# Full-width matmuls in place of quadrant-packed ones in the linear attention of a fused two-layer kernel

## The chip, the cores and the metric

The kernel runs on one core of a Trainium2 chip. The metric is the device time of one execution in microseconds (us), from the first to the last instruction of the program and what lies around it. All data are float32.

## What is computed

Two transformer blocks with adaptive layer norm over `x` of shape (8, 512, 256). The change touches only the attention part of the second block ("layer 1"), which has a depth of 4. In each depth, four heads of 32 features use local attention, and the other four use a causal linear attention over buckets of 64 tokens:

```python
def causal_linear_attn(q, k, v):      # (b, h, n, e), BUCKET = 64, e = 32
    q = jax.nn.softmax(q, axis=-1)
    k = jax.nn.elu(k) + 1.0
    bq, bk, bv = (z.reshape(b, h, u, BUCKET, e) for z in (q, k, v))
    k_cum = jnp.cumsum(bk.sum(axis=-2), axis=-2)
    ctx = jnp.einsum('bhund,bhune->bhude', bk, bv)
    ctx = jnp.cumsum(ctx, axis=2)
    ctx = ctx / (k_cum[..., None] + 1e-06)
    ctx = jnp.pad(ctx, ((0, 0), (0, 0), (1, 0), (0, 0), (0, 0)))[:, :, :-1]
    out = jnp.einsum('bhund,bhude->bhune', bq, ctx)
    return out.reshape(b, h, n, e)

for i in range(DEPTH):
    x = x + self_attention(layer_norm(x, ...), ...)
    h = layer_norm(x, ...)
    x = x + (gelu(h @ W1[i] + b1[i]) @ W2[i] + b2[i])
```

## The kernel before

The program runs `opening`, `layer0`, `layer1`, `cross` and `moe` one after the other. `layer1` makes 32 turns (`TURNS`, 4 depths by 8 sequences of 512 tokens) and one more to finish. Turn g does the attention of item g and, interleaved with it, the MLP of item g - 1; there is no reordering, each engine has its instructions in the order written, and semaphores tie the engines together.

TensorE's order in a turn g > 0 is: `project` (tokens by wtok, then q and k), the turned rows for the MLP, `scores` of blocks 0 and 1, then the loop over m = 0 to 7 of `hidden(g - 1, m)`, four matmul passes of 512 columns each. Into this loop other pieces are put: `linear_turn` after m = 0, `scores` of blocks 2 and 3 after m = 2, `context` after m = 3. After the loop come `linear_out`, then `down` in four parts with `probs_turn` between them, `values` and `out_proj`. `hidden` at m >= 2 waits for gelu m - 2 of ScalarE (L1309), since it writes the same one of two PSUM banks. An f32 matmul shows in the trace as two passes, each a weight load (LDWEIGHTS, engine PEld) and a matmul (PE).

`context` (L1385) makes, for each of the first 7 buckets u, the 32 x 32 product of keys and values of each of the four heads, with a column of ones that gives the sum of the keys: 28 matmuls with 32 stationary and 33 moving columns, head j in column group j of the array. Even buckets read 64 rows (the first half of a 128-token tile), odd buckets 128 (both halves, so they hold a sum of two buckets). VectorE's `context_sum` copies the result (L1177), adds the running sums in three steps (L1181), makes the reciprocal of the key sums (L1183, L1184) and scales (L1187). `linear_out` (L1397) multiplies the turned queries by each of these: 28 matmuls of 32 rows, 32 stationary and 64 moving columns, head j in row group j and column group j.

VectorE's order in a turn is `linear_in`, `stats_x` (some turns), `linear_mid`, `masked` of blocks 0 to 3, `modulate` (some turns), `context_sum`, then statistics and norms for the next item and the copies of the turned probabilities. `stats_x` and `modulate` run in turns 0 to 6, and again in turns 26 to 31, where GpSimd's `gated` runs too. ScalarE copies the projections out of PSUM: four times 384 columns to `tok` (L1290) and once 512 to `v_linear` (L1291).

Of the kernel before, what the change touches and what calls it, by code (L numbers as in the profile page):

```python
# [44 lines left out]
        "lin_out v_chain p_chain lin_shifted lin_exped lin_inverted lin_q_ready lin_k_ready gated "  # L45
        "products_ready scored scores_read expanded weighted reduced cross_shifted cross_exped cross_probs "
        "logits_shifted logits_exped chosen finished stored expert_weights0 expert_weights1 scattered0 "
        "scattered1 scattered2 scattered3 gathered0 gathered1 gathered2 gathered3 norm_stats norm_rstd "
        "normed_rows rows_stored turned_full turned_out logits_full ranks_full hots_ready pairs_used "
        "slots_ready moe_const moe_loaded in_full in_out up_full up_out down_full down_out base_done landed0 "  # L50
        "landed1 landed2 landed3 landed4 landed5 landed6 scaled summed gated1 cleared vec_loaded proj_loaded "
        "wo_loaded bo_loaded w1_loaded w2_loaded b2_loaded zeros_ready masks_ready p_steps v_steps stats1 "
        "rstd1 norm1 turn1_full h1_gain stats2 rstd2 norm2 turn2_full h2_gain tok_full tok_out qk_full qk_out "
        "score_full score_min exped inverted probs pt_full pt_out av_full ao_out qlT_full qlT_out ctx_full "
        "ctx_ready linout_full hidden_full gelu_done w2_full w2_added op_full op_added biased_o biased_2 "
        "misc_full0 misc_full1 misc_out0 misc_out1 fixed_ready fixed_placed heads_placed least0 pt_full0 "
        "pt_out0 pt_out1 p_steps0 v_steps0 stats0 rstd0 norm0 exped0 scores_full statsf rstdf normf gated0 "
        "ga_loaded0 ga_loaded1 gb_loaded0 gb_loaded1 stats_x rstd_x modulated rows_loaded0 rows_loaded1").split()
# [810 lines left out]
TURNS = DEPTH * B  # L869
PAIR = 2 * P  # L870
# [6 lines left out]
def layer1(c, d, start):  # L877
# [3 lines left out]
    with ExitStack() as st:  # L881
# [14 lines left out]
        tok = sb("tok", [P, NT, 3 * P])  # L896
        vlin = sb("v_linear", [P, NT, 4, HD1 + 1])
# [5 lines left out]
        ctx = sb("ctx", [P, NU - 1, HD1 + 1])  # L903
        ctxn = sb("ctx_normed", [P, NU - 1, HD1])
        kcum = sb("kcum", [P, NU - 1])
        mask = sb("mask", [P, PAIR])
# [107 lines left out]
        def _(pool):  # L1014
# [3 lines left out]
            nc.gpsimd.memset(vlin[:, :, :, HD1:HD1 + 1], 1.0)  # L1018
# [3 lines left out]
                                    channel_multiplier=1).then_inc(s["masks_ready"], 1)  # L1022
# [65 lines left out]
        def _(dve):  # L1088
# [85 lines left out]

            def context_sum(g):
                dve.wait_ge(s["ctx_full"], g + 1)
                steps(nc.vector.tensor_copy(ctx[:, :, :],  # L1177
                                            V[1][:, 0:(NU - 1) * (HD1 + 1)].rearrange("p (u n) -> p u n", n=HD1 + 1)))
                for u in range(2, NU - 1, 2):
                    hi = min(u + 2, NU - 1)  # L1180
                    steps(nc.vector.tensor_tensor(ctx[:, u:hi, :], ctx[:, u:hi, :],  # L1181
                                                  ctx[:, u - 1:u, :].to_broadcast([P, hi - u, HD1 + 1]), ALU.add))
                steps(nc.vector.tensor_scalar(kcum[:, :], ctx[:, :, HD1], 1e-6, None, ALU.add))  # L1183
                steps(nc.vector.reciprocal(kcum[:, :], kcum[:, :]))  # L1184
                if g:
                    dve.wait_ge(s["linout_full"], g)
                nc.vector.tensor_tensor(ctxn[:, :, :], ctx[:, :, 0:HD1],  # L1187
                                        kcum[:, :].unsqueeze(2).to_broadcast([P, NU - 1, HD1]), ALU.mult)\
                  .then_inc(s["ctx_ready"], 1)
# [17 lines left out]
            for g in range(TURNS + 1):  # L1207
# [9 lines left out]
                if g < TURNS:  # L1217
# [6 lines left out]
                    masked(g, (0, 1))  # L1224
                    masked(g, (2, 3))
                    if g + 1 < B:
                        modulate(g + 1)
                    if last >= 0:
                        modulate(B + last)
                    context_sum(g)  # L1230
# [36 lines left out]
        def _(act):  # L1267
# [18 lines left out]
            for g in range(TURNS + 1):  # L1286
                if g < TURNS:
                    for t in range(NT):
                        act.wait_ge(s["tok_full"], 4 * g + t + 1)
                        nc.scalar.copy(tok[:, t, :], S[:, t, 0:3 * P]).then_inc(s["tok_out"], 1)  # L1290
                    nc.scalar.copy(vlin[:, :, :, 0:HD1], S[:, :, 3 * P:4 * P].rearrange("p t (h e) -> p t h e", e=HD1))\  # L1291
                      .then_inc(s["lin_out"], 1)
                    act.wait_ge(s["qk_full"], 2 * g + 1)
                    nc.scalar.mul(qT[:, :], V[0][:, :], -float(HD1) ** -0.5).then_inc(s["qk_out"], 1)
                    act.wait_ge(s["lin_shifted"], 2 * g + 1)
                    nc.scalar.activation(tok[:, :, 0:P], tok[:, :, 0:P], ACT.Exp).then_inc(s["lin_exped"], 1)
                    act.wait_ge(s["lin_shifted"], 2 * g + 2)
                    nc.scalar.activation(kneg[:, :, :], kneg[:, :, :], ACT.Exp).then_inc(s["lin_exped"], 1)
                    act.wait_ge(s["qk_full"], 2 * g + 2)
                    nc.scalar.copy(kT[:, :], V[1][:, :]).then_inc(s["qk_out"], 1)  # L1300
# [30 lines left out]
        def _(pe):  # L1331
# [49 lines left out]
            def context(g):  # L1381
                for u in range(NU - 1):
                    rows = slice(0, BUCKET if u % 2 == 0 else P)
                    for j in range(4):
                        ins = nc.tensor.matmul(V[1][32 * j:32 * j + 32, u * (HD1 + 1):(u + 1) * (HD1 + 1)],  # L1385
                                               tok[rows, u // 2, P + 32 * j:P + 32 * j + 32],
                                               vlin[rows, u // 2, j, :],
                                               start=True, stop=True, tile_position=(0, 32 * j))
                ins.then_inc(s["ctx_full"], 1)

            def linear_out(g):
                pe.wait_ge(s["ctx_ready"], g + 1)
                for u in range(NU - 1):
                    cols = slice(BUCKET * (u + 1), BUCKET * (u + 2))
                    for j in range(4):
                        rows = slice(32 * j, 32 * j + 32)
                        ins = nc.tensor.matmul(V[0][rows, cols], ctxn[rows, u, :], qlT[rows, cols], start=True,  # L1397
                                               stop=True, tile_position=(32 * j, 32 * j))
# [30 lines left out]
            def values(g):  # L1429
                pe.wait_ge(s["pt_out"], 4 * g + 3)  # L1430
                for q in range(4):
# [3 lines left out]
                    for m, key in enumerate(keys):  # L1435
                        for j in range(4):
                            ins = nc.tensor.matmul(S[32 * j:32 * j + 32, 0, q * P:(q + 1) * P],  # L1437
                                                   tok[:, key, 2 * P + 32 * j:2 * P + 32 * j + 32],
# [20 lines left out]
            for g in range(TURNS + 1):  # L1459
# [7 lines left out]
                if attn:  # L1467
                    pe.wait_ge(s["lin_out"], g + 1)
# [4 lines left out]
                for m in range(MF):  # L1473
                    if mlp:
                        hidden(g - 1, m)
                    if attn:
                        if m == 0:
                            linear_turn(g)
                        if m == 2:
                            pe.wait_ge(s["score_min"], 16 * g + 8)  # L1480
                            scores(g, (2, 3))
                        if m == 3:
                            pe.wait_ge(s["lin_k_ready"], g + 1)
                            context(g)
                if mlp:
                    pe.wait_ge(s["w2_loaded"], 16 * ((g - 1) // B + 1))
                if attn:
                    pe.wait_ge(s["qlT_out"], g + 1)
# [943 lines left out]
```

## Time and profile before

| | |
|---|---|
| median of 3 runs | 3246.29 us (3236.17 to 3246.79) |
| the profiled execution | 3246.79 us, its span 3245.0 us |
| TensorE (PE) busy | 2931.1 us, 90% of the span |
| VectorE (DVE) busy | 1657.6 us, 51% |
| ScalarE (ACT) busy | 1369.5 us, 42% |
| GpSimd (POOL) busy | 856.0 us, 26% |
| layer 1's turns | from about 762 us to 2500 us |

Each engine has its own instruction stream. The row PEclk of the page gives the granted clock of TensorE in tenths of full speed (1.0 is 2.4 GHz, 0.5 is 1.2 GHz). In a timeline row the first number is the start, the second the time to the end of the last instruction of the group; a bracket says how long the engine sat idle before it and what it waited for. As matmuls overlap, the time that a group holds TensorE is the start of the next group less its own.

### The profile page before, as it was taken

To read this page: it belongs to the slowest core of one execution; us is meant where nothing else is said; L and a number is where in the kernel's file an instruction comes from. 1 tells how busy PE (TensorE), PEld (TensorE's weight loads), DVE (VectorE), ACT (ScalarE), POOL (GpSimd) and SP (SyncE) were. 2 spreads that over 40 slices of the span, in tenths; PEclk is the share of its full clock that TensorE was granted. 3 is DMA by queue.
4 is the path that set the end of the run, shared out by engine and by line. 5 is a ranking of instruction groups with operands and counts; after the bars stand their busy time and mean duration, and the time that the engine had idled before them with its cause. 6 is when DMAs were issued, how large, how long until landed. Compare 5 with 4: busy or idle time off the path is not lost. (4 is left out here: it accounts for less than half of the span.)

```text
span 3245.0 us, 52986 instructions
## 1 busy us (share of the span) xinstructions
PE 2931.1 (90%) x20772; PEld 1994.1 (61%) x20772; DVE 1657.6 (51%) x5057; ACT 1369.5 (42%) x2997; POOL 856.0 (26%) x830
## 2 busy tenths in 40 slices
PE   5889899975999999999999999999999688879993
PEld 2566666653575757666666666666565343668882
DVE  2566777644555544444444444455554576541114
ACT  2666666632444444445454535353433211112222
POOL 1001111122333332322323233233332100115554
PEclk8999999997999999999999999999999898669996
DMA  4110011004000000000000000100000000202325
GB/s 134 18 18 18 18 18 18 14 3 160 8 4 9 6 17 28 1 1 1 16 29 1 1 1 12 32 6 6 11 6 6 10 1 1 91 24 79 73 85 176
DMA packets 65135, 93.94 MB, mean 29 GB/s; under 512 B 9931, under 2 KB 52942, under 8 KB 63848
## 3 DMA queue, kind: packets, MB, share of 16 engines
q1 hardware_dynamic: 57208, 74.24, 7.9%
q0 software_dynamic: 7680, 16.32, 2.0%
q8 instruction: 166, 2.72, 0.4%
q14 instruction: 81, 0.66, 0.1%
HBM read 59.31 MB, written 27.36 MB: 27 GB/s over the span
## 5 line engine op out<-in xcount | busy, mean ns | idle before, releaser
L1371 PE MATMUL bank<-h2T,w 128*128 128x512 f32 x1024 | 479.4, 606 | 5.1 <-ACT gT L1309 3.7
L1409 PE MATMUL bank<-w,gT 128*128 128x256 f32 x2048 | 465.9, 381 | 0.0
L1409 PEld LDWEIGHTS bank<-w,gT 128*128 128x128 f32 x2048 | 379.3, 190 | 49.7 <-issue 0.5
L1046 POOL TENSOR_TENSOR prob<-prob,rsum 128x512 f32<-128x512 f32 (+1 forms) x256 | 238.1, 951 | 589.9 <-DVE rsum L1193 589.9
L1371 PEld LDWEIGHTS bank<-h2T,w 128*128 128x128 f32 x1024 | 182.4, 190 | 224.1 <-issue 173.9
L1309 ACT ACTIVATE gT<-bank,vec 128x512 f32<-128x512 f32 x256 | 175.1, 687 | 286.0 <-PE bank L1371 284.6
L633 ACT ACTIVATE y<-y,least 128x128 f32<-128x128 f32 (+3 forms) x512 | 251.9, 554 | 50.3 <-DVE least L520 50.2
L520 DVE CUSTOM_DVE_ANT_0 y<-bank,mask 128x128 f32<-128x128 f32 (+3 forms) x512 | 223.9, 486 | 77.0 <-PE bank L726 75.5
L1199 DVE COPY probT<-bank 128x1024 f32<-128x1024 f32 (+1 forms) x128 | 139.2, 1087 | 227.4 <-PE bank L1425 227.4
L1170 DVE CUSTOM_DVE_ANT_0 prob<-bank,mask 128x256 f32<-128x256 f32 (+1 forms) x512 | 164.3, 387 | 167.3 <-PE bank L1361 167.3
L1281 ACT ACTIVATE prob<-prob,least 128x256 f32<-128x256 f32 (+1 forms) x512 | 239.6, 471 | 15.8 <-DVE least L1170 15.4
L742 PE MATMUL bank<-ident,y 128*128 128x128 f32 x1280 | 186.2, 283 | 48.2 <-DVE probT L380 33.4
L1344 PE MATMUL bank<-wtok,hT 128*128 128x512 f32 x512 | 227.3, 597 | 1.0 <-ACT hT L1272 1.0
L742 PEld LDWEIGHTS bank<-ident,y 128*128 128x128 f32 x1280 | 145.3, 144 | 111.6 <-issue 88.7
L1326 ACT COPY aoT<-bank 128x512 f32<-128x512 f32 x32 | 18.8, 587 | 370.1 <-PE bank L1437 370.1
L1344 PEld LDWEIGHTS bank<-wtok,hT 128*128 128x128 f32 x512 | 98.1, 192 | 111.5 <-issue 109.9
L380 DVE COPY probT<-bank 128x512 f32<-128x512 f32 (+1 forms) x160 | 101.3, 633 | 125.5 <-PE bank L742 125.5
L1290 ACT COPY tok<-bank 128x384 f32<-128x384 f32 x128 | 61.3, 479 | 240.7 <-PE bank L1344 240.7
L1102 DVE TENSOR_SCALAR xn<-y,mv,rstd 128x256 f32<-128x256 f32 x256 | 132.9, 581 | 52.7 <-POOL rstd L1027 52.7
L2187 DVE COPY yout<-bank 128x512 f32<-128x512 f32 x40 | 27.6, 691 | 258.4 <-PE bank L2334 240.8
L2322 PE MATMUL bank<-inT,we 128*128 128x256 f32 x640 | 146.6, 382 | 2.4 <-ACT inT L2238 2.4
L2334 PE MATMUL bank<-we,score 128*128 128x256 f32 x640 | 144.6, 379 | 0.0
(291 smaller groups left out, 5074.9 us busy)
## 6 DMA issues: line engine op xcount, KB each, us to landing
w<-in_W SPq DMA_DIRECT2D x8, 1024.0 KB, 5.5
expert_parts<-zeros SPq DMA_DIRECT2D x8, 1024.0 KB, 16.0
we<-in_we SPq DMA_DIRECT2D x16, 512.0 KB
rows<-modulation SPq DMA_DIRECT2D x40, 128.0 KB, 3.0
x<-in_x SPq DMA_DIRECT2D x8, 512.0 KB, 9.8
prob<-score SPq DMA_DIRECT2D x64, 64.0 KB, 2.4
probT<-score SPq DMA_DIRECT2D x64, 64.0 KB, 2.4
y<-expert_parts SPq DMA_DIRECT2D x8, 512.0 KB, 8.8
```

The lines of the kernel that those rows point to most:

```text
L520: nc.vector.tensor_tensor_reduce(out=prob[:, j, FROM[tile]:FROM[tile] + width], in0=S[:, j, at:at + width], in1=mask[:, T - width:T], scal ...
L633: ins = nc.scalar.activation(one, one, ACT.Exp, bias=least[:, n % 2, tile, j:j + 1], scale=-1.0)
L742: ins = nc.tensor.transpose(H[at % 2][:, col:col + P], prob[:, j0 + j, src:src + P], c.ident[:, :])
L1046: nc.gpsimd.tensor_tensor(two, two, rsum[:, at:at + 2].unsqueeze(2).to_broadcast([P, 2, width]), ALU.mult).then_inc(s["probs"], 1)
L1170: nc.vector.tensor_tensor_reduce(out=prob[:, at, from_col(q):PAIR], in0=S[:, j, off:off + width], in1=mask[:, from_col(q):PAIR], scale=1.0 ...
L1281: nc.scalar.activation(one, one, ACT.Exp, bias=least[:, at:at + 1], scale=-1.0, accum_out=sums[:, at:at + 1]).then_inc(s["exped"], 1)
L1309: nc.scalar.activation(gT[:, m, :], M[m % 2][:, :], ACT.Gelu, bias=v[:, 4 * KD + m:4 * KD + m + 1]).then_inc(s["gelu_done"], 1)
L1344: ins = nc.tensor.matmul(S[:, t, :], hT[:, k, 1 + t * P:1 + (t + 1) * P], wtok[:, k, :], start=(k == 0), stop=(k == KD - 1))
L1371: ins = nc.tensor.matmul(M[m % 2][:, :], w1[:, k, m * P:(m + 1) * P], h2T[:, k, :], start=(k == 0), stop=(k == KD - 1))
L1409: ins = nc.tensor.matmul(M[i][:, (t % 2) * D:(t % 2 + 1) * D], gT[:, m, t * P:(t + 1) * P], w2[:, m, :], start=(m == 0), stop=(m == MF - 1))
L2322: ins = nc.tensor.matmul(UP[(2 * j + i) % 4][:, (m % 2) * CHUNK_T:(m % 2 + 1) * CHUNK_T], w1[e % 2][:, k, m * P:(m + 1) * P], inT[j % 2][: ...
L2334: ins = nc.tensor.matmul(DOWN[j % 2][:, t * D:(t + 1) * D], gT[j % 2][:, k, t * P:(t + 1) * P], w2[e % 2][:, k, :], start=(k == 0), stop=( ...
```

## The change

`tok` grows to hold the values of the linear heads too, and a column of ones behind them; `v_linear` and its copy go, and the copy to `tok` moves 512 columns instead of 384. `context` makes one matmul per bucket, with 128 stationary and 129 moving columns: all four heads against all four. It is cut into three parts of 3, 3 and 1 buckets, after m = 1, m = 4 and m = 5, in banks V[1], V[0], V[1]. VectorE takes each part out with a multiplication by a mask `own` that holds ones in the 32 x 32 blocks of the diagonal and zeros elsewhere (`context_out`), and works on 129 columns per bucket where it had 33. `linear_out` makes one matmul per bucket, with the 128 x 128 block-diagonal `bd` as its stationary operand and 64 moving columns. GpSimd sets up `own` before the first turn.

```diff
@@ the list of semaphores: lin_out goes, ctx_out comes @@
@@ -867,6 +867,10 @@
 
 
 TURNS = DEPTH * B
+VL = 2 * P
+LIN = VL + P
+CTXN = P + 1
+CTXW = P + 4
 PAIR = 2 * P
 
 
@@ -893,16 +897,16 @@
         vec = sb("vec", [P, DEPTH, 8 + MF])
         qT = sb("qT1", [P, T])
         kT = sb("kT1", [P, T])
-        tok = sb("tok", [P, NT, 3 * P])
-        vlin = sb("v_linear", [P, NT, 4, HD1 + 1])
+        tok = sb("tok", [P, NT, LIN + P + 4])
         kneg = sb("kneg", [P, NT, P])
         qmax = sb("qmax", [P, NT, 4])
         qsum = sb("qsum", [P, NT, 4])
         qinv = sb("qinv", [P, NT, 4])
         qlT = sb("qlT", [P, T])
-        ctx = sb("ctx", [P, NU - 1, HD1 + 1])
-        ctxn = sb("ctx_normed", [P, NU - 1, HD1])
+        ctx = sb("ctx", [P, NU - 1, CTXN])
         kcum = sb("kcum", [P, NU - 1])
+        bd = sb("bd", [P, NU - 1, P])
+        own = sb("own", [P, 1, CTXN])
         mask = sb("mask", [P, PAIR])
         least = sb("least1", [P, 16])
         sums = sb("sums1", [P, 16])
@@ -1015,11 +1019,18 @@
             steps = Steps(pool, s["p_steps"])
             nc.gpsimd.memset(zeros[:, :], 0.0).then_inc(s["zeros_ready"], 1)
             nc.gpsimd.memset(aoT[:, 1, 0:BUCKET], 0.0)
-            nc.gpsimd.memset(vlin[:, :, :, HD1:HD1 + 1], 1.0)
+            nc.gpsimd.memset(tok[:, :, LIN + P:LIN + P + 1], 1.0)
+            nc.gpsimd.memset(own[:, :, :], 1.0)
             steps(nc.gpsimd.memset(mask[:, :], 0.0))
             cur = mask[:, P:PAIR]
             nc.gpsimd.affine_select(out=cur, in_=cur, compare_op=ALU.is_ge, fill=BIG, base=0, pattern=[[-1, P]],
-                                    channel_multiplier=1).then_inc(s["masks_ready"], 1)
+                                    channel_multiplier=1)
+            blocks = own[:, 0, 0:P].rearrange("p (h e) -> p h e", e=HD1)
+            steps(nc.gpsimd.affine_select(out=blocks, in_=blocks, compare_op=ALU.is_ge, fill=0.0, base=0,
+                                          pattern=[[-HD1, 4], [0, HD1]], channel_multiplier=1))
+            nc.gpsimd.affine_select(out=blocks, in_=blocks, compare_op=ALU.is_ge, fill=0.0, base=HD1 - 1,
+                                    pattern=[[HD1, 4], [0, HD1]], channel_multiplier=-1)\
+              .then_inc(s["masks_ready"], 1)
 
             def rstd(stats, count, done):
                 pool.wait_ge(s[stats], count)
@@ -1172,20 +1183,25 @@
                                                        scale=1.0, scalar=3e38, op0=ALU.add, op1=ALU.min,
                                                        accum_out=least[:, at:at + 1]).then_inc(s["score_min"], 1)
 
+            def context_out(g, r):
+                dve.wait_ge(s["ctx_full"], 3 * g + r + 1)
+                lo, hi = 3 * r, min(3 * r + 3, NU - 1)
+                src = V[(1, 0, 1)[r]][:, 0:(hi - lo) * CTXW].rearrange("p (u n) -> p u n", n=CTXW)[:, :, 0:CTXN]
+                nc.vector.tensor_tensor(ctx[:, lo:hi, :], src, own[:, :, :].to_broadcast([P, hi - lo, CTXN]),
+                                        ALU.mult).then_inc(s["ctx_out"], 1)
+
             def context_sum(g):
-                dve.wait_ge(s["ctx_full"], g + 1)
-                steps(nc.vector.tensor_copy(ctx[:, :, :],
-                                            V[1][:, 0:(NU - 1) * (HD1 + 1)].rearrange("p (u n) -> p u n", n=HD1 + 1)))
+                dve.wait_ge(s["ctx_out"], 3 * (g + 1))
                 for u in range(2, NU - 1, 2):
                     hi = min(u + 2, NU - 1)
                     steps(nc.vector.tensor_tensor(ctx[:, u:hi, :], ctx[:, u:hi, :],
-                                                  ctx[:, u - 1:u, :].to_broadcast([P, hi - u, HD1 + 1]), ALU.add))
-                steps(nc.vector.tensor_scalar(kcum[:, :], ctx[:, :, HD1], 1e-6, None, ALU.add))
+                                                  ctx[:, u - 1:u, :].to_broadcast([P, hi - u, CTXN]), ALU.add))
+                steps(nc.vector.tensor_scalar(kcum[:, :], ctx[:, :, P], 1e-6, None, ALU.add))
                 steps(nc.vector.reciprocal(kcum[:, :], kcum[:, :]))
                 if g:
                     dve.wait_ge(s["linout_full"], g)
-                nc.vector.tensor_tensor(ctxn[:, :, :], ctx[:, :, 0:HD1],
-                                        kcum[:, :].unsqueeze(2).to_broadcast([P, NU - 1, HD1]), ALU.mult)\
+                nc.vector.tensor_tensor(bd[:, :, :], ctx[:, :, 0:P],
+                                        kcum[:, :].unsqueeze(2).to_broadcast([P, NU - 1, P]), ALU.mult)\
                   .then_inc(s["ctx_ready"], 1)
 
             def invert(g, q):
@@ -1222,11 +1238,14 @@
                         stats_x(B + last)
                     linear_mid(g)
                     masked(g, (0, 1))
+                    context_out(g, 0)
                     masked(g, (2, 3))
                     if g + 1 < B:
                         modulate(g + 1)
                     if last >= 0:
                         modulate(B + last)
+                    context_out(g, 1)
+                    context_out(g, 2)
                     context_sum(g)
                     invert(g, 0)
                     if g + 1 < TURNS:
@@ -1287,9 +1306,7 @@
                 if g < TURNS:
                     for t in range(NT):
                         act.wait_ge(s["tok_full"], 4 * g + t + 1)
-                        nc.scalar.copy(tok[:, t, :], S[:, t, 0:3 * P]).then_inc(s["tok_out"], 1)
-                    nc.scalar.copy(vlin[:, :, :, 0:HD1], S[:, :, 3 * P:4 * P].rearrange("p t (h e) -> p t h e", e=HD1))\
-                      .then_inc(s["lin_out"], 1)
+                        nc.scalar.copy(tok[:, t, 0:LIN + P], S[:, t, :]).then_inc(s["tok_out"], 1)
                     act.wait_ge(s["qk_full"], 2 * g + 1)
                     nc.scalar.mul(qT[:, :], V[0][:, :], -float(HD1) ** -0.5).then_inc(s["qk_out"], 1)
                     act.wait_ge(s["lin_shifted"], 2 * g + 1)
@@ -1378,24 +1395,18 @@
                     ins = nc.tensor.transpose(V[0][:, r * P:(r + 1) * P], tok[:, r, 0:P], c.ident[:, :])
                 ins.then_inc(s["qlT_full"], 1)
 
-            def context(g):
-                for u in range(NU - 1):
+            def context(g, r):
+                for i, u in enumerate(range(3 * r, min(3 * r + 3, NU - 1))):
                     rows = slice(0, BUCKET if u % 2 == 0 else P)
-                    for j in range(4):
-                        ins = nc.tensor.matmul(V[1][32 * j:32 * j + 32, u * (HD1 + 1):(u + 1) * (HD1 + 1)],
-                                               tok[rows, u // 2, P + 32 * j:P + 32 * j + 32],
-                                               vlin[rows, u // 2, j, :],
-                                               start=True, stop=True, tile_position=(0, 32 * j))
+                    ins = nc.tensor.matmul(V[(1, 0, 1)[r]][:, i * CTXW:i * CTXW + CTXN], tok[rows, u // 2, P:2 * P],
+                                           tok[rows, u // 2, LIN:LIN + CTXN], start=True, stop=True)
                 ins.then_inc(s["ctx_full"], 1)
 
             def linear_out(g):
                 pe.wait_ge(s["ctx_ready"], g + 1)
                 for u in range(NU - 1):
                     cols = slice(BUCKET * (u + 1), BUCKET * (u + 2))
-                    for j in range(4):
-                        rows = slice(32 * j, 32 * j + 32)
-                        ins = nc.tensor.matmul(V[0][rows, cols], ctxn[rows, u, :], qlT[rows, cols], start=True,
-                                               stop=True, tile_position=(32 * j, 32 * j))
+                    ins = nc.tensor.matmul(V[0][:, cols], bd[:, u, :], qlT[:, cols], start=True, stop=True)
                 ins.then_inc(s["linout_full"], 1)
 
             def down(g, lo, hi):
@@ -1435,7 +1446,7 @@
                     for m, key in enumerate(keys):
                         for j in range(4):
                             ins = nc.tensor.matmul(S[32 * j:32 * j + 32, 0, q * P:(q + 1) * P],
-                                                   tok[:, key, 2 * P + 32 * j:2 * P + 32 * j + 32],
+                                                   tok[:, key, VL + 32 * j:VL + 32 * j + 32],
                                                    probT[:, q, m, j * P:(j + 1) * P],
                                                    start=(m == 0), stop=(m == len(keys) - 1),
                                                    tile_position=(0, 32 * j))
@@ -1465,7 +1476,7 @@
                     for half in range(KD):
                         turn(half, "turn2_full")
                 if attn:
-                    pe.wait_ge(s["lin_out"], g + 1)
+                    pe.wait_ge(s["tok_out"], 4 * (g + 1))
                     pe.wait_ge(s["qk_out"], 2 * (g + 1))
                     scores(g, (0, 1))
                 if mlp:
@@ -1476,16 +1487,21 @@
                     if attn:
                         if m == 0:
                             linear_turn(g)
+                        if m == 1:
+                            pe.wait_ge(s["lin_k_ready"], g + 1)
+                            context(g, 0)
                         if m == 2:
                             pe.wait_ge(s["score_min"], 16 * g + 8)
                             scores(g, (2, 3))
-                        if m == 3:
-                            pe.wait_ge(s["lin_k_ready"], g + 1)
-                            context(g)
+                        if m == 4:
+                            pe.wait_ge(s["qlT_out"], g + 1)
+                            context(g, 1)
+                        if m == 5:
+                            pe.wait_ge(s["ctx_out"], 3 * g + 1)
+                            context(g, 2)
                 if mlp:
                     pe.wait_ge(s["w2_loaded"], 16 * ((g - 1) // B + 1))
                 if attn:
-                    pe.wait_ge(s["qlT_out"], g + 1)
                     linear_out(g)
                 pieces = NT * MF
                 at = 0
```

## Rows read from the trace of the kernel before

**Rows 1.** which share of TensorE's clock was granted, in 40 slices of the span (the page).

```profile
PEclk8999999997999999999999999999999898669996
```

**Rows 2.** windows between linear_outs of turns 1, 7, 25 and 31: length, then busy time of each engine, granted clock.

```profile
839.11:1161.73 322.62, 321.99 (x2305) 210.45 (x2304) 173.29 (x566) 147.09 (x348) 103.37 (x101) 1.00 0.03 9
1161.73:2128.33 966.60, 965.99 (x6913) 631.32 (x6912) 450.14 (x1458) 441.68 (x1044) 288.44 (x270) 1.00 0.04 11
2128.33:2458.60 330.27, 323.33 (x2305) 209.98 (x2304) 183.60 (x580) 146.59 (x348) 116.46 (x106) 1.00 0.03 8
```

**Rows 3.** timeline of TensorE in turn 19: start, time, line, tiles, shapes, count.

```profile
1790.88 3.90 PE L1371 MATMUL bank<-h2T,w 128*128 128x512 f32 x8
1794.71 1.15 PE L1361 MATMUL bank<-kT,qT 32*128 32x256 f32 x16
1795.78 1.98 PE L1371 MATMUL bank<-h2T,w 128*128 128x512 f32 x4
1797.70 1.45 PE L1385 MATMUL bank<-v_linear,tok 64*32 64x33 f32 x56
1799.08 7.13 PE L1371 MATMUL bank<-h2T,w 128*128 128x512 f32 x16
1806.14 0.98 PE L1397 MATMUL bank<-qlT,ctx_normed 32*32 32x64 f32 x56
1807.06 4.58 PE L1409 MATMUL bank<-w,gT 128*128 128x256 f32 x20
...
1814.94 1.04 PE L1425 MATMUL bank<-ident,prob 128*128 128x128 f32 x8
1815.81 3.19 PE L1409 MATMUL bank<-w,gT 128*128 128x256 f32 x14
```

**Rows 4.** timeline of TensorE's weight loads in the same turn.

```profile
1792.79 0.30 PEld L1371 LDWEIGHTS bank<-h2T,w 128*128 128x128 f32 x2 [0.86 <-ACT gT L1309]
...
1799.61 0.19 PEld L1371 LDWEIGHTS bank<-h2T,w 128*128 128x128 f32 x1 [0.24 <-issue]
1800.04 0.19 PEld L1371 LDWEIGHTS bank<-h2T,w 128*128 128x128 f32 x1 [0.24 <-issue]
```

**Rows 5.** timeline of TensorE in turn 29, one of the last six.

```profile
2332.68 1.88 PE L1371 MATMUL bank<-h2T,w 128*128 128x512 f32 x4
2335.17 1.98 PE L1371 MATMUL bank<-h2T,w 128*128 128x512 f32 x4 [0.61 <-ACT gT L1309]
```

**Rows 6.** window over 32 router matmuls of 8 columns: length, matmuls, loads, clock.

```profile
2827.81:2834.64 6.83, 6.83 (x32) 6.74 (x32) 0.50 0.00 0
```

**Rows 7.** timeline of VectorE, turn 19, then two rows of turns 28 and 29.

```profile
1799.21 0.40 DVE L1177 COPY ctx<-bank 128x231 f32<-128x231 f32 x1 [0.45 <-PE bank L1385]
1799.65 0.72 DVE L1181 TENSOR_TENSOR ctx<-ctx 128x66 f32<-128x66 f32 x3
...
1800.84 0.39 DVE L1187 TENSOR_TENSOR ctx_normed<-ctx,kcum 128x224 f32<-128x224 f32 x1
...
1817.15 0.68 DVE L1145 TENSOR_TENSOR y<-y,bank 128x512 f32<-128x512 f32 x1
...
2287.71 1.67 DVE L1128 SCALAR_TENSOR_TENSOR y<-y,rstdx,rows 128x256 f32<-128x256 f32 x4
...
2326.76 1.22 DVE L1110 TENSOR_TENSOR x<-x,y 128x1024 f32<-128x1024 f32 x1
```

**Rows 8.** timeline of ScalarE, turn 19.

```profile
1837.25 0.48 ACT L1290 COPY tok<-bank 128x384 f32<-128x384 f32 x1 [1.24 <-PE bank L1344]
1837.62 0.59 ACT L1291 COPY v_linear<-bank 128x512 f32<-128x512 f32 x1
```

**Rows 9.** timelines of TensorE in turn 0 and of GpSimd at the start.

```profile
791.25 1.71 PE L1397 MATMUL bank<-qlT,ctx_normed 32*32 32x64 f32 x56 [6.89 <-DVE ctx_normed L1187]
...
749.62 0.31 POOL L1019 MEMSET mask<- 128x256 f32 x1
750.08 0.29 POOL L1021 TENSOR_SCALAR_AFFINE_SELECT mask<-mask 128x128 f32<-128x128 f32 x1
```

More of the change, by code:

```diff
@@ L44 @@
 SEMS = ("load aux store resid_ready mod_ready vbank_full vbank_empty diff_ready mixed_ready squared_ready "
[L45 to L58, printed above, removed]
+        "v_chain p_chain lin_shifted lin_exped lin_inverted lin_q_ready lin_k_ready gated products_ready "
@@ new lines @@
+        "scored scores_read expanded weighted reduced cross_shifted cross_exped cross_probs logits_shifted "
+        "logits_exped chosen finished stored expert_weights0 expert_weights1 scattered0 scattered1 scattered2 "
+        "scattered3 gathered0 gathered1 gathered2 gathered3 norm_stats norm_rstd normed_rows rows_stored "
+        "turned_full turned_out logits_full ranks_full hots_ready pairs_used slots_ready moe_const moe_loaded "
+        "in_full in_out up_full up_out down_full down_out base_done landed0 landed1 landed2 landed3 landed4 "
@@ new lines @@
+        "landed5 landed6 scaled summed gated1 cleared vec_loaded proj_loaded wo_loaded bo_loaded w1_loaded "
+        "w2_loaded b2_loaded zeros_ready masks_ready p_steps v_steps stats1 rstd1 norm1 turn1_full h1_gain "
+        "stats2 rstd2 norm2 turn2_full h2_gain tok_full tok_out qk_full qk_out score_full score_min exped "
+        "inverted probs pt_full pt_out av_full ao_out qlT_full qlT_out ctx_full ctx_out ctx_ready linout_full "
[3 rows of a table added]
+        "gb_loaded0 gb_loaded1 stats_x rstd_x modulated rows_loaded0 rows_loaded1").split()
```

3 rows, old and new, of the table SEMS are left out of this document.

## The prediction

> **What bounds the kernel now.** I read the page first: its row of TensorE's clock shows full or nearly full speed in the slices of layer 1 [rows 1], so durations there can be taken as they stand. Next I cut layer 1 into windows from one `linear_out` to another: turns 2 to 7 take 53.8 us each, turns 8 to 25 take 53.70 us, turns 26 to 31 take 55.05 us, with the clock at 1.00, which is 2.4 GHz, and TensorE busy for all but 0.6 us of the first two windows and 7 us of the third [rows 2]. VectorE is busy for under 60% and ScalarE and GpSimd for less. So the time of layer 1 is the sum of what TensorE does in a turn, and a change counts by what it adds to that sum. The rest was read from the timeline of TensorE in one turn [rows 3], its weight loads [rows 4], one of the long turns [rows 5], and VectorE's rows of the same turn [rows 7].
>
> **Three unit prices.** First, a pass. A pass of `hidden`, 512 columns, takes 0.43 us (one load to the next, 1799.61 to 1800.04) [rows 4]. A pass of 128 stationary and 128 moving columns takes (1815.81 - 1814.94) / 8 = 0.109 us [rows 3].
>
> Second, a change of the array's form. The 16 passes of `hidden` from 1799.08 to 1806.14 should hold 16 x 0.429 = 6.86 us and hold 7.06; the four from 1795.78 to 1797.70 should hold 1.72 and hold 1.92. The `scores` group of 32-row matmuls holds 1.07 us where four passes of 256 columns would be 0.86 [rows 3]. So each stretch between two changes of form carries 0.20 us that its passes do not explain: the array empties before the next form's first load, and that load is not hidden. For loads of 128 columns I take 0.20 us per change, as these three stretches show.
>
> Does a change from 64 rows to 128 rows count as one, with the column width kept? L1385 speaks for it. It holds 1.38 us for 56 passes of 33 columns, 0.197 us per bucket, and L1397 holds 0.92 us for 56 passes of 64 columns, 0.131 us per bucket [rows 3]. Fewer columns take longer, and what differs is that L1385's buckets alternate between 64 and 128 rows and L1397's don't.
>
> The Trainium skill, TensorEngine Tiling, section Tiling Modes, lists 64x128 beside 128x128 as configurations of their own and says that changing the mode drains TensorE. By that rule the sum below stands; without it, it is that of rival B.
>
> Third, a pass with few moving columns but 128 stationary ones. The router's matmuls have 8 moving columns and take 6.83 / 32 = 0.213 us each at clock 0.50 [rows 6], so 0.107 us at full clock: the load sets the price. The bound from below is 0.066 us, L1397's 0.92 / 14 for four quadrants together [rows 3]. I take 0.107, because `linear_out` will load 128 columns too.
>
> **What TensorE pays now.** `context` holds 1.38 us and makes a second stretch of `hidden`, so it costs 1.38 + 0.20 = 1.58 us a turn. `linear_out` costs 0.92 + 0.20 = 1.12 us [rows 3]. Together 2.70 us.
>
> **What it will pay.** `context`: 7 buckets of two passes of 129 columns, 14 x 0.109 = 1.53 us. Changes of form: part one is 64, 128, 64 rows between full-width `hidden` stretches, which makes 4; part two is 128, 64, 128, which makes 2; part three is 64, which makes 2. Eight changes at 0.20 to 0.21 are 1.64 us, together 3.17. `linear_out`: 14 x 0.107 = 1.50 us, and no change of form, as `hidden` and `down` on either side are full-width too.
>
> **What is given back.** `hidden` m = 2 waits for ScalarE's gelu 0 [rows 4]. The stretch m = 1, m = 2 holds 3.83 us where eight passes are 3.43 and the emptying before `scores` is 0.09, so the wait is worth 0.30 us [rows 3]. Part one of `context` (3 x 0.42 + 0.20 = 1.45 us) now stands between m = 1 and m = 2 and uses this wait up. In the six long turns the wait is larger: 2335.17 - 2332.68 less 1.72 is 0.77, plus 0.11 for the exposed load, 0.88 us [rows 5]. It is used up too.
>
> **What lies beside.** ScalarE's fourth copy to `tok` grows from 0.48 to about 0.59 us, the length of its 512-column copy, and that copy goes [rows 8]; VectorE's queries start 0.11 us later. In normal turns GpSimd has them ready before TensorE asks, so it costs nothing; in the six long turns TensorE waits for that chain, so 0.11. The new wait for the keys ahead of part one stands one hidden stage earlier than before, but they are ready before m = 0 ends. Behind that wait are `hidden`, `scores` and everything that they feed; were the keys late by x, the turn would grow by x.
>
> VectorE's chain grows most. From L1177, 0.40 us for 231 columns out of PSUM, and L1145, 0.68 for 512, the price is near 1.0 ns per column over a fixed 0.17; from L1187 (224, 0.39) and L1110 (1024, 1.22) it is the same out of SBUF [rows 7]. So the parts come out in 0.56, 0.56 and 0.30 us, the three sums cost 0.43, 0.43 and 0.30 where they were 0.23 each, and the scaling over 896 columns costs 1.09 instead of 0.39. Only what follows part three is in the way of `linear_out`: 0.30 + 1.16 + the two small steps 0.44 + 1.09 + some 0.2 for handing over is 3.2 us. Between the end of part three and the end of m = 7 TensorE has 2 x 1.72 = 3.43 us of `hidden`, and 0.2 more from the change of form. So it fits, with 0.2 to 0.4 us to spare. In the turns with `modulate` (2 x 1.67 us [rows 7]) its end and the second copy still fall about when part three is done. If the cover fails, each us that it is late costs one: I carry up to 0.5 us a turn in the range. The statistics, `normalise` and the norm after it have a slack of several us before `probs_turn` and move with the rest.
>
> **Once only.** GpSimd's setup ends on the path to VectorE's start: two selects and two memsets more, at 0.29 and up to 0.31 us, about 1.0 us. In turn 0 there is no MLP to hide under, and TensorE already stands 6.89 us for VectorE's chain [rows 9]; this grows by about 2 us for the longer steps and 1 for `scores` moved behind part one. Together 4 us.
>
> **The sum.** A normal turn: -0.30 - 1.58 + 3.17 + 1.50 - 1.12 = +1.67 us. A long turn: -0.88 - 1.58 + 3.17 + 1.50 - 1.12 + 0.11 = +1.20 us. 25 x 1.67 + 6 x 1.20 + 4 = 41.8 + 7.2 + 4 = 53 us. The profiled execution took 3246.79 us, which gives 3299.8; it is 0.5 us above the median of the runs, so against the median, too, I say 3300, rounded.
>
> **Rivals.**
> A, the forecast: 3300 us.
> B, no price for going from 64 to 128 rows. For it: no row shows that change at 128 columns. Against: L1385 as above. `context` is then 1.53 us, a normal turn -0.30 - 1.58 + 1.53 + 1.50 - 1.12 = +0.03; in a long turn part one (0.65) hides inside the wait, -0.65 - 1.58 + 1.53 + 1.50 - 1.12 + 0.11 = -0.21. With the 4 us: 3250 us.
> C, the other side: loads of the next pass and form run wholly under whatever is running, so that full-width passes cost their moving columns alone. `linear_out` is then 14 x 0.066 = 0.92, a normal turn -0.30 - 1.58 + 1.53 + 0.92 - 1.12 = -0.55, a long one -0.79, the total -14, 3232 us. The router rows speak against it [rows 6]. It decides from a pass of `linear_out` under about 0.06 us, with the changes of form free.
> D, the forecast with VectorE's chain late for `linear_out`, at 0.5 us a turn: 3315 us. For it: the margin is 0.2 to 0.4 us by a sum of eight terms. Against: each term has a near row.
>
> The Trainium skill, TensorE: Matmul & The Clock Gate, section Wait, 56ns, puts a floor of about 25 ns between the starts of two matmuls; an estimate from it would make `linear_out`'s 56 passes 1.4 us and the gain from dropping instructions larger. The trace does not agree here: four quadrants together, a pass every 16 ns [rows 3].
>
> **How the numbers follow.** Chances: A 0.70, B 0.14, C 0.05, D 0.08, others 0.03. A's own range, with the price of a change between 0.15 and 0.22 us and the one-off terms between 2 and 6 us, is 3286 to 3308. With B taken in, and part of D, the range is 3247 to 3312. A measurement of this kernel can tell a change of about 0.5%, 16 us, from none. Slower by more: A, D and some of the others, 0.80. Within: B, half of C, 0.15. Faster: 0.05.
>
> **What would show it.** In the profile after: L1397's successor with 14 passes 0.107 us apart and no gap on either side; the parts of `context` with gaps of 0.2 us at each change between 64 and 128 rows, 3.2 us in all three; no wait for gelu at m = 2; turns of 55.4 us; hardly any wait of TensorE for `bd`. Wrong it would be if buckets of 64 and of 128 rows follow one another 0.22 us apart (B), if `linear_out`'s passes start closer than 0.1 us (C), or if TensorE waits for VectorE before `linear_out` (D).

## The result

The changed kernel takes 3290.79 us (median of 4 runs, 3289.68 to 3298.93) against 3241.99 us of the kernel before (4 runs, 3236.17 to 3246.79). The ratio is 1.0156, with a 95% interval from 1.013 to 1.0183: 1.6% slower, clear of no change. The forecast was 53 us more; the medians differ by 48.8 us, the two profiled executions (3298.67 and 3246.79 us) by 51.9. The forecast's 3300 us is 9 us above the median.

The windows of the profile after, cut at `linear_out` as in [rows 2] (length, then busy time of each engine, granted clock):

```profile
843.96:1176.32 332.36, 332.36 (x1801) 220.81 (x1800) 186.58 (x580) 146.33 (x342) 102.19 (x101) 1.00 0.03 8
1176.32:2173.40 997.08, 997.08 (x5401) 662.44 (x5400) 490.09 (x1495) 440.61 (x1026) 288.13 (x271) 1.00 0.03 10
2173.40:2511.01 337.61, 333.68 (x1801) 220.34 (x1800) 198.42 (x600) 146.22 (x342) 117.56 (x109) 1.00 0.03 8
```

Turns 2 to 7 take 55.39 us (332.36 / 6), turns 8 to 25 take 55.39, turns 26 to 31 take 56.27; [rows 2] gave 53.77, 53.70 and 55.05. TensorE is busy for the whole of the first two windows, so each us that it got more is in the time. The differences are 9.7, 30.5 and 7.3 us; with 3.75 us up to turn 0's `linear_out` (795.00 against 791.25 [rows 9]) and 1.1 in turn 1 they make 52.4 us, which is the loss.

Not all of this is the change's doing. The code ahead of layer 1 is the same in all kernels here, and yet layer 1 does not begin at the same time in their profiled executions. These are GpSimd's first instruction of layer 1 in the kernel before; the same in the changed kernel, with the last one of its setup; and the first one again in the kernel of the first experiment below:

```profile
747.75 1.80 POOL L1016 MEMSET zeros<- 128x2048 f32 x1 [3.14 <-POOLq L310]
```

```profile
748.13 1.80 POOL L1020 MEMSET zeros<- 128x2048 f32 x1 [3.14 <-POOLq L310]
...
751.24 0.31 POOL L1031 TENSOR_SCALAR_AFFINE_SELECT own<-own 128x128 f32<-128x128 f32 x1
```

```profile
734.96 1.80 POOL L1020 MEMSET zeros<- 128x2048 f32 x1 [3.13 <-POOLq L310]
```

Of the 3.75 us, 0.38 are there when layer 1 begins. And 13 us lie between the changed kernel and the first experiment's ahead of any code in which they differ. The cause of this was not looked for; it means that a total can be some us off for reasons outside layer 1, while turns of one kind agree to 0.01 us within each trace where the clock is 1.00. So the argument below goes by the turns.

The timeline of TensorE in turn 19, which answers to [rows 3]; L1388 is `hidden`, L1401 `context`, L1378 `scores`, L1409 `linear_out`, L1420 `down`:

```profile
1824.63 1.88 PE L1388 MATMUL bank<-h2T,w 128*128 128x512 f32 x4
1826.44 1.32 PE L1401 MATMUL bank<-tok 64*128 64x129 f32 x6
1827.69 1.98 PE L1388 MATMUL bank<-h2T,w 128*128 128x512 f32 x4
1829.61 1.15 PE L1378 MATMUL bank<-kT,qT 32*128 32x256 f32 x16
1830.68 3.70 PE L1388 MATMUL bank<-h2T,w 128*128 128x512 f32 x8
1834.22 1.22 PE L1401 MATMUL bank<-tok 128*128 128x129 f32 x6
1835.28 1.88 PE L1388 MATMUL bank<-h2T,w 128*128 128x512 f32 x4
1837.09 0.49 PE L1401 MATMUL bank<-tok 64*128 64x129 f32 x2
1837.50 3.70 PE L1388 MATMUL bank<-h2T,w 128*128 128x512 f32 x8
1841.04 1.67 PE L1409 MATMUL bank<-qlT,bd 128*128 128x64 f32 x14
1842.55 4.54 PE L1420 MATMUL bank<-w,gT 128*128 128x256 f32 x20
1846.92 0.60 PE L1436 MATMUL bank<-ident,prob 128*128 128x128 f32 x4
```

In the kernel before, the row behind the stretch of `down` that starts at 1807.06 [rows 3] is

```profile
1811.48 0.60 PE L1425 MATMUL bank<-ident,prob 128*128 128x128 f32 x4
```

Each piece is read as the start of the next row less its own. The three parts hold 1.25, 1.06 and 0.41 us, 2.72 together, where the packed one held 1.38 [rows 3]: 1.34 more. The stretches of `hidden` from m = 1 to m = 7 hold 12.62 us where they held 12.81: more changes of form lie in them, but no wait for gelu, 0.19 less. `linear_out` holds 1.51 us instead of 0.92, and the stretch of `down` behind it, now without a change of form ahead of it, is 4.37 us instead of 4.42: 0.54 more. The sum is 1.69 us, and a turn grew by 1.69.

VectorE's rows for the steps behind part three, in the place of [rows 7], and under them TensorE's loads of `bd`:

```profile
1837.61 0.29 DVE L1190 TENSOR_TENSOR ctx<-bank,own 128x129 f32<-128x129 f32 x1 [1.57 <-PE bank L1401]
1837.94 1.22 DVE L1197 TENSOR_TENSOR ctx<-ctx 128x258 f32<-128x258 f32 x3
...
1839.63 1.09 DVE L1203 TENSOR_TENSOR bd<-ctx,kcum 128x896 f32<-128x896 f32 x1
```

```profile
1840.84 1.73 PEld L1409 LDWEIGHTS bank<-qlT,bd 128*128 128x128 f32 x14 [0.47 <-issue]
```

`bd` is ready at 1840.72, its first load starts at 1840.84 and, at 0.11 us, ends some 0.09 us before the last pass of `hidden` is over at 1841.04. Nothing is lost, but hardly anything is to spare.

### The profile page after: what moved, and what is told of

Its sections match the earlier page's. It is cut to its first block and busy times, and to the rows that moved or that the text cites. A ratio compares the mean times of both kernels' runs of the same rounds, so it can differ in the third digit from the quotient of the medians.

```text
span 3296.9 us, 47644 instructions
## 1 busy us (share of the span) xinstructions
PE 2990.3 (91%) x18084; PEld 2051.9 (62%) x18084; DVE 1728.7 (52%) x5121; ACT 1367.1 (41%) x2965; POOL 855.5 (26%) x833
## 5 line engine op out<-in xcount | busy, mean ns | idle before, releaser
L1388 PE MATMUL bank<-h2T,w 128*128 128x512 f32 x1024 | 483.8, 606 | 0.1
L1420 PE MATMUL bank<-w,gT 128*128 128x256 f32 x2048 | 464.4, 380 | 0.0
L1420 PEld LDWEIGHTS bank<-w,gT 128*128 128x128 f32 x2048 | 379.5, 190 | 46.9 <-issue 0.5
L1388 PEld LDWEIGHTS bank<-h2T,w 128*128 128x128 f32 x1024 | 179.8, 190 | 184.4 <-issue 158.7
L1309 ACT COPY tok<-bank 128x512 f32<-128x512 f32 x128 | 75.0, 586 | 230.1 <-PE bank L1361 230.1
```

The source lines that it names most:

```text
L1388: ins = nc.tensor.matmul(M[m % 2][:, :], w1[:, k, m * P:(m + 1) * P], h2T[:, k, :], start=(k == 0), stop=(k == KD - 1))
L1420: ins = nc.tensor.matmul(M[i][:, (t % 2) * D:(t % 2 + 1) * D], gT[:, m, t * P:(t + 1) * P], w2[:, m, :], start=(m == 0), stop=(m == MF - 1))
```

## The experiments

Each kernel was run in three rounds beside the kernel before, whose median was 3239.58 us in the first four and 3240.63 us in the last three. These two groups ran on two different chips, so totals are set against the kernel before of their own group, or turns against turns. Where a window is shown, it runs from turn 7's `linear_out` to turn 25's unless said otherwise: 18 turns.

**All buckets read 128 rows.** The changed kernel, with

```diff
-                    rows = slice(0, BUCKET if u % 2 == 0 else P)
+                    rows = slice(0, P)
```

> The changed kernel, with every bucket's context matmul reading 128 rows, so that even buckets take in the other half of their tile as well (that part of the result is another one). Theory (each change between the 64-row and the 128-row form costs about 0.2 us, eight a turn): no changes are left in the three parts, 8 x 0.205 = 1.64 us a turn less, a normal turn 53.75 us instead of 55.39, the total about 51 us under the changed kernel, ratio to before near 1.000. Rival B/other (the width of the matmuls and VectorE's larger steps make the loss, the number of rows does not matter): turn stays 55.39 us, ratio 1.016.

Measured: 3249.37 us (9 runs), ratio 1.0032 (1.0018 to 1.0045). Its windows for turns 2 to 7 and for turns 8 to 25, then TensorE in turn 19:

```profile
828.63:1153.75 325.12, 324.31 (x1800) 218.74 (x1801) 186.08 (x579) 146.23 (x342) 102.23 (x100) 1.00 0.03 9
1153.75:2124.55 970.80, 970.80 (x5401) 656.19 (x5401) 489.90 (x1495) 440.65 (x1026) 288.26 (x270) 1.00 0.03 11
```

```profile
1787.79 0.83 PE L1401 MATMUL bank<-tok 128*128 128x129 f32 x6
1788.46 1.88 PE L1388 MATMUL bank<-h2T,w 128*128 128x512 f32 x4
...
1794.89 0.83 PE L1401 MATMUL bank<-tok 128*128 128x129 f32 x6
1795.55 1.88 PE L1388 MATMUL bank<-h2T,w 128*128 128x512 f32 x4
1797.27 0.39 PE L1401 MATMUL bank<-tok 128*128 128x129 f32 x2
1797.49 3.60 PE L1388 MATMUL bank<-h2T,w 128*128 128x512 f32 x8
1800.95 1.75 PE L1409 MATMUL bank<-qlT,bd 128*128 128x64 f32 x14
1802.53 1.73 PE L1420 MATMUL bank<-w,gT 128*128 128x256 f32 x7
```

The same matmuls with the same columns now hold 0.67, 0.66 and 0.22 us where they held 1.25, 1.06 and 0.41, that is 0.111 us a pass, and a turn is 53.93 us instead of 55.39. So without the alternation of rows 1.46 us of a turn's loss of 1.69 go. (The packed kernel alternates too, and pays for it; see the fifth experiment.) It is 0.18 us less than expected. Some 0.10 of this is another wait that begins to show: the last stretch of `hidden` holds 3.46 us where eight passes are 3.43, and `linear_out` 1.58 instead of 1.51, as its first load waits for VectorE: it starts at 1800.92, so at 0.11 us it ends only after 1800.95.

```profile
1800.92 1.64 PEld L1409 LDWEIGHTS bank<-qlT,bd 128*128 128x128 f32 x14 [0.66 <-issue]
```

In turns 2 to 7, in all but the last of which `modulate` runs too, a turn is 54.19 us on average, and TensorE stands idle:

```profile
991.34 1.75 PE L1409 MATMUL bank<-qlT,bd 128*128 128x64 f32 x14 [0.16 <-DVE bd L1203]
```

The bracket names the next wait: VectorE's steps were hidden in the changed kernel only because the changes of form delayed TensorE as well.

**`linear_out` alone packed again.** The changed kernel, with

```diff
-                    ins = nc.tensor.matmul(V[0][:, cols], bd[:, u, :], qlT[:, cols], start=True, stop=True)
+                    for j in range(4):
+                        rows = slice(32 * j, 32 * j + 32)
+                        ins = nc.tensor.matmul(V[0][rows, cols], bd[rows, u, rows], qlT[rows, cols], start=True,
+                                               stop=True, tile_position=(32 * j, 32 * j))
```

> The changed kernel with linear_out alone put back to four quadrant matmuls per bucket, which read the diagonal blocks of bd; the context stays full-width. Theory (the load of 128 stationary columns bounds a pass): linear_out goes from 1.56 us to 1.12 with its two changes of form, a normal turn 54.95 us, total 14 us under the changed kernel, ratio 1.011. Rival (the loss in linear_out is nothing or is hidden by the two changes of form it spares): turn 55.39 us or more, ratio 1.016.

Measured: 3278.49 us (4 runs), ratio 1.0121 (1.0099 to 1.0142). The window, and TensorE at `linear_out`:

```profile
1169.54:2158.50 988.96, 988.96 (x6158) 647.69 (x6157) 490.01 (x1495) 440.41 (x1026) 288.53 (x271) 1.00 0.03 10
```

```profile
1825.21 3.70 PE L1388 MATMUL bank<-h2T,w 128*128 128x512 f32 x8
1828.84 0.98 PE L1411 MATMUL bank<-qlT,bd 32*32 32x64 f32 x56
1829.76 4.58 PE L1423 MATMUL bank<-w,gT 128*128 128x256 f32 x20
1834.18 0.60 PE L1439 MATMUL bank<-ident,prob 128*128 128x128 f32 x4
```

A turn is 988.96 / 18 = 54.94 us, 0.45 less than with the full-width form: 56 packed passes hold 0.92 us, the stretch of `hidden` before them is 0.09 us longer than in the changed kernel (3.63 against 3.54) and that of `down` behind them 0.05 (4.42 against 4.37), together 1.06; 14 full-width passes hold 1.51. Fewer instructions took longer: each full-width pass of 64 moving columns takes 0.108 us, about what a router pass of 8 moving columns takes at full clock, 0.107 [rows 6]. Both load 128 columns.

**The packed context moved up.** The kernel before, with

```diff
-                        if m == 3:
+                        if m == 1:
                             pe.wait_ge(s["lin_k_ready"], g + 1)
                             context(g)
```

> The kernel before, with its packed context moved from after m = 3 to after m = 1, nothing else. Theory (a piece there uses up the wait for gelu 0): 0.30 us less in a normal turn (53.40 us), 0.88 in the six long ones (54.17), total 13 us less, ratio 0.996. Rival (the wait moves on to a later hidden stage or to scores): turns stay 53.70 and 55.05, ratio 1.000.

Measured: 3227.11 us (7 runs), ratio 0.9961 (0.995 to 0.9972). The windows for turns 8 to 25 and 26 to 31:

```profile
1154.22:2115.42 961.20, 961.20 (x6914) 632.75 (x6913) 448.63 (x1458) 441.74 (x1044) 288.25 (x270) 1.00 0.04 11
2115.42:2440.43 325.01, 321.72 (x2306) 210.43 (x2305) 183.60 (x580) 146.59 (x348) 115.57 (x105) 1.00 0.03 8
```

A turn is 53.40 us and a long one 54.17, to the hundredth what was expected. The wait for gelu 0 was worth 0.30 and 0.88 us, and `context`, put there, uses it up.

**Buckets ordered by rows in the changed kernel.** Parts (1, 3, 5), (0, 2, 4), (6), with VectorE writing every second bucket of `ctx`:

```diff
-                for i, u in enumerate(range(3 * r, min(3 * r + 3, NU - 1))):
+                for i, u in enumerate(((1, 3, 5), (0, 2, 4), (6,))[r]):
...
-                lo, hi = 3 * r, min(3 * r + 3, NU - 1)
+                lo, hi, n = ((1, 6, 3), (0, 5, 3), (6, 7, 1))[r]
...
-                nc.vector.tensor_tensor(ctx[:, lo:hi, :], src, own[:, :, :].to_broadcast([P, hi - lo, CTXN]),
+                nc.vector.tensor_tensor(ctx[:, lo:hi:2, :], src, own[:, :, :].to_broadcast([P, n, CTXN]),
```

> The changed kernel with its buckets put in the order 1, 3, 5 (all of 128 rows) in part one, 0, 2, 4 in part two, 6 in part three, all work kept. Theory (price per change of form): changes in and around the parts go from eight to four, 4 x 0.205 = 0.82 us a turn less, a normal turn 54.57 us, total 25 us under the changed kernel, ratio 1.008. Rival (the cost is of the 64-row matmuls themselves, not of the change): turn stays 55.39 us, ratio 1.016.

Measured: 3271.34 us (4 runs), ratio 1.0095 (1.0072 to 1.0118). The window, and TensorE at parts one and two:

```profile
1169.57:2152.66 983.09, 983.09 (x5401) 657.19 (x5400) 489.95 (x1495) 440.68 (x1026) 288.25 (x271) 1.00 0.03 10
```

```profile
1811.05 0.83 PE L1401 MATMUL bank<-tok 128*128 128x129 f32 x6
1811.72 1.88 PE L1388 MATMUL bank<-h2T,w 128*128 128x512 f32 x4
...
1818.23 0.93 PE L1401 MATMUL bank<-tok 64*128 64x129 f32 x6
1819.10 1.98 PE L1388 MATMUL bank<-h2T,w 128*128 128x512 f32 x4
```

A turn is 54.62 us, 0.77 under the changed kernel for four changes fewer, 0.19 us each. Three buckets of 64 rows one after the other hold 0.87 us with a change on either side, three of 128 rows 0.67 with none. So it is the change that costs, not the 64-row matmul. All arithmetic is kept here, which the first experiment does not do, and both give about the same price: there it is 1.46 / 8 = 0.18 us, or 0.20 with the 0.10 us of the other wait added.

**The packed context moved up and ordered by rows.** The kernel before with the move above and

```diff
-                for u in range(NU - 1):
+                for u in (1, 3, 5, 0, 2, 4, 6):
```

> The kernel before with its packed context after m = 1 and its buckets in the order 1, 3, 5, 0, 2, 4, 6, so that the array's form changes once inside it and not six times. Theory (each change costs its emptying, 0.09 us, and the exposed load, here of 32 columns): five changes fewer at 0.11 to 0.12 us, 0.58 us a turn less than with the move alone, a normal turn 52.8 us, total 18 us under that kernel, ratio to before 0.990. Rival (the packed passes of 33 columns are bound by something else, so the order of the buckets does not matter): a normal turn 53.40 us, ratio 0.996.

Measured: 3212.71 us (4 runs), ratio 0.9918 (0.9901 to 0.9934).

```profile
1146.51:2095.70 949.19, 949.19 (x6913) 624.50 (x6912) 448.77 (x1458) 441.71 (x1044) 288.50 (x270) 1.00 0.04 11
```

```profile
1766.82 0.78 PE L1385 MATMUL bank<-v_linear,tok 128*32 128x33 f32 x56
1767.53 1.98 PE L1371 MATMUL bank<-h2T,w 128*128 128x512 f32 x4
```

The packed `context` holds 0.71 us instead of 1.38 with the same 56 passes; a turn is 52.73 us, 0.67 under the move alone, 0.13 us for each of five changes. The expected 0.58 was a little low. This is also the fairer mark for the full-width form: with the buckets sorted by rows in both, it takes 54.62 us a turn (the experiment before) and the packed one 52.73.

**And `scores` of blocks 2 and 3 right behind it.** The last kernel, with

```diff
                             context(g)
-                        if m == 2:
                             pe.wait_ge(s["score_min"], 16 * g + 8)
                             scores(g, (2, 3))
```

> As the kernel with the early packed context ordered by rows, and scores of blocks 2 and 3 moved up to follow it at once, ahead of m = 2. Theory: one change of form through full width less, about 0.2 us a turn, so a normal turn 52.6 us, total 24 us under the move alone, ratio 0.989. Rival (scores now waits for VectorE's masks of blocks 0 and 1, above all in the long turns): no gain over that kernel, ratio 0.990 or more.

Measured: 3204.22 us (4 runs), ratio 0.9893 (0.9877 to 0.991), the fastest of all, 36 us under the kernel before. The windows for turns 8 to 25 and 26 to 31:

```profile
1141.64:2087.24 945.60, 945.60 (x6914) 626.06 (x6913) 448.60 (x1458) 441.49 (x1044) 288.31 (x270) 1.00 0.03 11
2087.24:2407.04 319.80, 316.51 (x2305) 208.18 (x2304) 183.67 (x580) 146.51 (x348) 116.40 (x106) 1.00 0.03 9
```

A turn is 52.53 us, 0.20 less again for one change of form less, and `scores` does not wait in the long turns (53.30).

**Part three later.** The changed kernel, with

```diff
-                        if m == 5:
+                        if m == 6:
                             pe.wait_ge(s["ctx_out"], 3 * g + 1)
                             context(g, 2)
```

> The changed kernel with part three of the context after m = 6 instead of m = 5, all work and all changes of form kept. Theory (VectorE's chain behind part three takes 3.2 us and lies hidden with 0.1 us to spare under m = 6 and m = 7): TensorE waits for bd in every turn for 1.72 - 0.1 = 1.6 us, a normal turn 57.0 us, total 50 us over the changed kernel, ratio 1.031. Rival (the chain has more slack than that, or the next parts of the turn take the delay up): turn 55.4 to 56.0 us, ratio 1.016 to 1.022.

Measured: 3366.47 us (4 runs), ratio 1.0399 (1.0382 to 1.0417), 76 us over the changed kernel where 50 were expected. TensorE in one turn, and windows over two turns, the one that ends there and the next, and over the start of the first of them:

```profile
1872.19 1.98 PE L1388 MATMUL bank<-h2T,w 128*128 128x512 f32 x4
1875.56 1.75 PE L1409 MATMUL bank<-qlT,bd 128*128 128x64 f32 x14 [1.38 <-DVE bd L1203]
```

```profile
1816.87:1875.56 58.69, 57.30 (x300) 38.02 (x301) 27.34 (x84) 24.46 (x58) 15.89 (x15) 0.97 0.00 1
1875.56:1932.57 57.01, 55.63 (x300) 36.72 (x301) 27.34 (x84) 24.46 (x58) 15.89 (x15) 1.00 0.00 1
1816.87:1824.50 7.63, 7.63 (x34) 6.68 (x35) 4.54 (x13) 7.08 (x26) 4.50 (x6) 0.78 0.00 0
```

The second turn is 57.01 us, as expected: TensorE waits for `bd`. The first is 58.69 us, 1.68 more, and its clock is 0.97. The third row shows where: in the 7.63 us from `linear_out` to the end of the first stretch of `down`, the granted clock is 0.78 on average, so part of them ran at 1.2 GHz. What TensorE had done just before was to stand for 1.38 us. So the miss is not in the chain's length but in the clock. Turns 2 to 25 take 1390.2 us, 22 more than 24 x 57.01: 13 of these 24 turns are the longer kind. Turn 26 is too, and the five behind it, with the same wait of 1.38 us, are not. With the 50 us expected, 14 x 1.68 makes 74 of the 76. In the windows of the other kernels shown here the clock is 1.00. Why one turn falls and the next does not stays open.

## Why the prediction was right, and where it was off

**TensorE is the bound and a turn is the sum of its pieces.** Held: 55.39 us against 55.4 forecast, 56.27 against 56.25.

**A change between 64 and 128 rows counts as a change of form.** This was the step on which it all hung (rival B at 3250 us). The first experiment takes the alternation away, and a turn falls from 55.39 to 53.93 us; the fourth keeps the arithmetic and gives 0.19 us per change. (That the first lands at 3249.37 us, on rival B's figure, is partly chance: it is 9.8 us over the kernel before of its rounds, where rival B's sum has 4.) Forecast was 0.205, and eight of them. The Trainium skill, TensorEngine Tiling, section Key Properties, says that changing the mode, not just the tile, drains TensorE: these runs agree in that each change costs time, 0.19 us with a 128-column load behind it and 0.13 us with loads of 32 columns. How a change splits can be read from the timeline after. The stretch of `hidden` that only ends at a change holds 1.81 us (1824.63 to 1826.44) where four passes are 1.72, and one that only begins at a change 3.54 (1830.68 to 1834.22) where eight are 3.43: 0.09 us before a change and 0.11 behind it.

**`linear_out` bound by its loads.** Held; the term was 1.50 us and measured 1.51, 0.108 us a pass. What was mis-sized is the old side of the same term, 1.12 us: the second experiment shows 1.06, as the change back to full width behind the packed passes exposes 0.05 us and not 0.11. The term of `context`, 3.17 us, came to 3.13: 2.72 in the parts, and 12.62 - 28 x 0.429 - 0.20 = 0.41 around them, where 0.20 is what goes with `scores`. With these the sum is -0.30 - 1.58 + 3.13 + 1.51 - 1.06 = 1.70. So that 1.67 came so near 1.69 is in part luck: 0.07 us missed on one side and 0.04 on the other. Rival C, in which a pass costs its moving columns and changes are free, is out by the 0.108 us a pass and by the fourth experiment.

**The wait for gelu.** 0.30 and 0.88 us, both confirmed by the third experiment.

**VectorE's chain hidden.** It was hidden, but the margin of 0.2 to 0.4 us was 0.09. The length, 3.2 us, was a little short: from 1837.61 to 1840.72 is 3.1, and 0.1 before and 0.1 after for handing over make 3.3, under a cover of 3.54 us (1837.50 to 1841.04). What the sum left out was that `linear_out`'s first load must itself be done while `hidden` runs, which takes 0.11 us of the margin. Rival D did not happen here, but the first experiment shows it at once when the changes of form go.

**Once only.** 4 us for setup and turn 0. Up to turn 0's `linear_out` 3.75 were measured, of which 0.38 came from ahead of layer 1. The setup took 0.8 where about 1.0 was forecast (its last select ends at 751.55 against 750.37 [rows 9], less 0.38), and turn 0 took 2.6 where 3 were. Turn 1 grew by 1.1 us and not 1.67, and turns 2 to 7 by 1.62; turns 8 to 25 grew by 1.69, the last six by 1.22. That 53 came within 0.6 of 52.4 is these small misses partly cancelling. The span grew by 51.9; the stages after layer 1 account for the last half us. Neither this nor turn 1 was followed up.

## What to carry to other kernels

On a kernel bound by TensorE, count the passes, the columns of each load and the changes of form, not the instructions: here 56 matmuls a turn became 14, and each turn grew by 1.7 us. A row slice of 64 next to one of 128 is such a change, even with all 128 columns; sorting the buckets by their rows and putting odd-shaped pieces side by side, into a place where TensorE waits anyway, made the packed kernel 1.1% faster with the same arithmetic. A chain on another engine that is covered by such a cost becomes the next wait when the cost is taken away.

## What had not been expected of the hardware

With part three moved back, TensorE stands for 1.38 us once in a turn of 57 us, and in 13 of turns 2 to 25, but in only one of the last six, part of the turn then ran at 1.2 GHz, at 1.68 us a time. The changed kernel, which has no such wait, shows a clock of 1.00 in turns 2 to 31, and the kernel before too, with a wait of 0.61 us in its long turns [rows 5]. That the wait is the cause is argued from this comparison; no run varies its length. And packed passes can follow one another very closely: 56 of them, four at a time, in 0.71 us, which is 0.05 us for each four, with one change of form among them.
